# Finer waits, an earlier layer norm and another order of splits at the borders between four blocks of tokens

**Profile.** How to read it: one execution, slowest core, us unless ns; L and a number is a source line. 1 busy time by engine, 2 the same in 40 slices (tenths; PEclk the granted TensorE clock), 3 DMA queues, 4 the chain that set the end, 5 groups by cost and what they waited for, 6 DMA issues and landing times. The chain is left out here.

```text
span 2590.5 us, 33890 instructions
## 1 busy us (share of the span) xinstructions
PE 2530.7 (98%) x11184; PEld 2081.2 (80%) x11184; DVE 1655.8 (64%) x2533; ACT 971.6 (38%) x1304; POOL 1545.1 (60%) x1481
## 2 busy tenths in 40 slices
PE   6999999999999999999999999999999999999998
PEld 5788888888778888888777888888877888888886
DVE  7556655678756555567865556666866566655577
ACT  5433333334533333334443333332544333333342
POOL 3988897710287777761048777775105877777400
PEclk9999999999999999999999999999999999999999
DMA  5222322223111111121311111113221111121220
GB/s 178 90 106 97 114 105 73 74 97 130 49 66 49 49 57 57 67 107 55 142 51 59 51 57 57 65 49 114 90 98 57 57 57 49 49 73 49 97 91 33
DMA packets 66652, 198.36 MB, mean 77 GB/s; under 512 B 8118, under 2 KB 8630, under 8 KB 60150
## 3 DMA queue, kind: packets, MB, share of 16 engines
q1 hardware_dynamic: 66550, 197.12, 21.1%
HBM read 174.03 MB, written 23.07 MB: 76 GB/s over the span
## 5 line engine op out<-in xcount | busy, mean ns | idle before, releaser
L479 POOL TENSOR_TENSOR p_lo<-units,p_hi 128x512 fp32r<-128x512 f32 x256 | 381.1, 1509 | 330.1 <-ACT p_hi L998 330.1
L1362 DVE TENSOR_TENSOR act<-ps,act 128x512 f32<-128x512 f32 x576 | 389.9, 686 | 146.3 <-PE ps L556 132.3
L998 ACT ACTIVATE p_hi<-units 128x512 fp32r<-128x512 f32 x256 | 160.4, 628 | 646.1 <-DVE units L1368 462.1
L554 PE MATMUL ps<-p_hi,w_lo_c 128*128 128x512 f32 x1024 | 399.6, 390 | 0.0
L555 PE MATMUL ps<-p_lo,w_hi_c 128*128 128x512 f32 x1024 | 398.5, 389 | 0.0
L556 PE MATMUL ps<-p_hi,w_hi_c 128*128 128x512 f32 x1024 | 398.5, 389 | 0.0
L465 POOL TENSOR_TENSOR w_lo_a<-raw_a,w_hi_a 128x512 fp32r<-128x512 f32 (+1 forms) x256 | 294.8, 1184 | 166.1 <-ACT w_hi_a L895 165.9
L1395 DVE TENSOR_TENSOR acc<-ps,acc 128x512 f32<-128x512 f32 x480 | 311.5, 686 | 44.1 <-PE ps L556 43.5
L554 PE MATMUL ps<-z_hi,w_lo_a 128*128 128x512 f32 x768 | 302.9, 394 | 19.2 <-ACT units L963 11.7
L555 PE MATMUL ps<-z_lo,w_hi_a 128*128 128x512 f32 x768 | 301.2, 392 | 0.0
L556 PE MATMUL ps<-z_hi,w_hi_a 128*128 128x512 f32 x768 | 300.9, 392 | 0.0
(11 more groups left out here) (241 smaller groups left out, 4928.9 us busy)
## 6 DMA issues: line engine op xcount, KB each, us to landing
raw_a<-Wi_in SPq DMA_DIRECT2D x64, 512.0 KB, 3.2
raw_b<-Wi_in SPq DMA_DIRECT2D x64, 512.0 KB, 3.2
raw_c<-Wo_in SPq DMA_DIRECT2D x64, 512.0 KB, 3.6
wide<-g_in SPq DMA_DIRECT2D x8, 1024.0 KB, 5.9
w_hi_a<-pre_hi SPq DMA_DIRECT2D x8, 1024.0 KB, 4.8
w_lo_a<-pre_lo SPq DMA_DIRECT2D x8, 1024.0 KB, 6.9
w_hi_b<-pre_hi SPq DMA_DIRECT2D x8, 1024.0 KB, 4.7
w_lo_b<-pre_lo SPq DMA_DIRECT2D x8, 1024.0 KB, 6.9
```

The lines of the kernel that those rows point to most:

```text
L479: pool.tensor_tensor(p_lo[:, i, :], units[:, i, :], p_hi[:, i, :].bitcast(F32), ALU.subtract).then_inc(p_lo_ready, 1)
L554: pe.matmul(dst, w[1], v[0], start=first, stop=False)
L998: act.activation(p_hi[:, tile_at, :], units[:, tile_at, :], ACT.Copy).then_inc(p_hi_ready, 1)
L1362: dve.tensor_tensor(dst, ps[:, bank, :], other, ALU.add).then_inc(sum_ready, 1)
```

**Starting point.**

- median of 3 runs: 2591.57 us (2589.86 to 2591.95)
- profiled execution: 2592.36 us, span 2590.5 us
- TensorE (PE) matmuls: 2530.7 us busy, 98%
- TensorE weight loads (PEld): 2081.2 us, 80%
- VectorE (DVE): 1655.8 us, 64%
- GpSimd (POOL): 1545.1 us, 60%
- ScalarE (ACT): 971.6 us, 38%
- granted TensorE clock, mean: 0.994

**Reference program.**

```python
x = x + x @ W[category] + b[category]                     # layer 0
x = x + (x @ A.T) @ B.T + emb                             # layer 1, rank 16
# layer 2: an expert's FFN and a shared one, both D=512 -> 2048 -> 512, mixed by softmax weights of token 0
x = x + expert_out * w0 + share_out * w1                  # each: (gelu(x @ wi0) * (x @ wi1)) @ wo
# layer 3
ctx = causal_ema(x, tau_ctx)
gated = x * sigmoid(concat(x, ctx) @ Wg + bg)
mod = 0.5 + sigmoid(gelu(x @ Wn1 + bn1) @ Wn2 + bn2)
traces = [causal_ema(gated * mod[d], tau[d]) for d in range(2)]
temporal = sum_d traces[d] * softmax(blend)[d]
gate = sigmoid(temporal @ Wtemp + btemp)
soma = gelu(x @ Wsoma + bsoma)
out = (soma * gate) @ Wout
x = x + layernorm(out) * gamma + beta
```

**Modification.** TensorE waits for the low parts of u (`u_lo_ready`) and of the temporal traces (`tp_lo_ready`) tile by tile, inside the first group of products, where it waited for all four tiles before. In blocks that have a next one, VectorE does the four layer norms of the first half in front of the fourth trace of the second half, and ScalarE moves that trace's split between the next block's `z_tiles`. In `combos` the low parts of T1, T4 and z are subtracted as their inputs come, in another order, with ScalarE's high parts and TensorE's counts following. In the first pass of a block GpSimd makes the weight sums of both gate and up operands (`combine` 0 and 1) before its splits.

```diff
 # GpSimd, quad(q, side)
+                    first = isinstance(q, int) and q == 0
                     if not (isinstance(q, int) and q == NQ - 1):
                         combine(0, blk, q + 1)
-                    if not (isinstance(q, int) and q == 0):
+                    if first:
+                        combine(1, blk, q + 1)
+                    else:
                         down_rest(blk, q, side)
...
                     up_rest(0, blk, q + 1)
-                    if isinstance(q, int) and q == 0:
+                    if first:
                         down_rest(blk, q, side)
-                    combine(1, blk, q + 1)
+                    else:
+                        combine(1, blk, q + 1)
 # TensorE, up(): product X1 with T2, X2 with T3, later X1 with T4
-                    pe.wait_ge(t_lo_ready, blk * 10 + 5)
+                    pe.wait_ge(t_lo_ready, blk * 10 + 8)
...
-                    pe.wait_ge(t_lo_ready, blk * 10 + 7)
...
-                    pe.wait_ge(t_lo_ready, blk * 10 + 8)
+                    pe.wait_ge(t_lo_ready, blk * 10 + 9)
 # TensorE, temporal(h)
-                    pe.wait_ge(tp_lo_ready, per_tile + (h + 1) * KT)
...
                         for k in range(KT):
+                            if m == 0:
+                                pe.wait_ge(tp_lo_ready, per_tile + (h * KT + k + 1))
 # TensorE, out_rows(h)
-                    pe.wait_ge(u_lo_ready, per_tile + (h + 1) * KT)
...
                         for k in range(KT):
+                            if i == 0:
+                                pe.wait_ge(u_lo_ready, per_tile + (h * KT + k + 1))
 # ScalarE, parts
+            def z_part(m, blk):
+                act.wait_ge(z_ready, blk * (HV * KT) + KT + m + 1)
+                act.activation(tile(z_hi, m, 1), tile(acc[:, 1], m, 1), ACT.Copy).then_inc(t_hi_ready, 1)
+
             def early_combos(blk):
                 combo_part(T1, 0, blk)
                 combo_part(T1, 1, blk)
+
+            def mid_combos(blk):
                 combo_part(T4, 0, blk)
+                z_part(2, blk)
 
             def late_combos(blk):
-                for j, k in ((T2, 0), (T2, 1), (T3, 0), (T3, 1), (T4, 1)):
+                for j, k in ((T2, 0), (T3, 0), (T3, 1), (T2, 1), (T4, 1)):
                     combo_part(j, k, blk)
-                for m in (2, 3):
-                    act.wait_ge(z_ready, blk * (HV * KT) + KT + m + 1)
-                    act.activation(tile(z_hi, m, 1), tile(acc[:, 1], m, 1), ACT.Copy).then_inc(t_hi_ready, 1)
+                z_part(3, blk)
 # ScalarE, first copy of a block's first pass
-                        act.wait_ge(t_lo_ready, blk * 10 + 2)
+                        act.wait_ge(t_lo_ready, blk * 10 + 3)
 # ScalarE, end of a block
-                for m in range(1, KT):
+                for m in range(1, KT - 1):
                     temporal_part(1, m)
                 if nxt:
                     act.wait_ge(ln_in_done, blk * (HV * TT) + TT)
                     x_hi(1, blk + 1)
-                z2_beta(1)
-                if nxt:
-                    z_tiles(0, blk + 1)
+                    z2_beta(1)
+                    z_tiles(0, blk + 1, range(3))
+                    temporal_part(1, KT - 1)
+                    z_tiles(0, blk + 1, range(3, KT))
                     z_parts(blk + 1)
...
-                    z_tiles(1, blk + 1, range(KT), u_waits=per_tile + KT)
+                    z_tiles(1, blk + 1, range(2), u_waits=per_tile + KT)
                     early_combos(blk + 1)
+                    z_tiles(1, blk + 1, range(2, 3), u_waits=per_tile + KT)
+                    mid_combos(blk + 1)
+                    z_tiles(1, blk + 1, range(3, KT), u_waits=per_tile + KT)
                     late_combos(blk + 1)
 # VectorE, combos()
                 new(T1, 1, 1, z(1, 0))
+                low((T1, 0), (T1, 1))
                 arrived(2)
                 new(T3, 0, 2, z(0, 1))
                 new(T2, 0, 2, t_sum(T1, 0), 2)
                 last_sum(0, 4)
-                low((T1, 0), (T1, 1))
+                low((T4, 0),)
+                z_low(2)
                 arrived(3)
                 new(T3, 1, 3, z(1, 1))
                 new(T2, 1, 3, t_sum(T1, 1))
                 last_sum(1, 7)
-                low((T4, 0), (T2, 0), (T2, 1), (T3, 0), (T3, 1), (T4, 1))
-                for m in (2, 3):
-                    z_low(m)
+                low((T2, 0), (T3, 0), (T3, 1), (T2, 1), (T4, 1))
+                z_low(3)
                 for i in range(TT):
                     norm(i)
 # VectorE, end of a block
-                traces(1, 3, lambda: temporal_rest(1, 2))
                 if nxt:
                     x_lo(0, blk + 1)
-                    layer_norm(0, 0)
+                    for i in range(TT):
+                        layer_norm(0, i)
+                    traces(1, 3, lambda: temporal_rest(1, 2))
                     temporal_rest(1, 3)
-                    for i in range(1, TT):
-                        layer_norm(0, i)
                     x_lo(1, blk + 1)
```

More of the change, by code:

```diff
@@ L940, in _ @@
             early_combos(0)
+            mid_combos(0)
             late_combos(0)
```

**Estimate beforehand.** TensorE, busy 2530.7 of 2590.5 us, was taken to bound the kernel, so only its waits could be won. Terms of 17 us less about 2 gave 15 us, so 2577 us, range 2570 to 2586.

**After the run.** The edit saved 1.0% of the run time.

The kernel took 2564.9 us (2564.42 to 2566.33, four runs) against 2591.76 us before in the same comparison, a ratio of 0.9899 with a 95% interval of 0.9882 to 0.9916.

What follows compares the result with a forecast made beforehand.

Steps and rivals of the forecast that it cites:

- the swap as a cost: GpSimd's swapped sums fill an idle 1.87 us but may push the following 4.93 us split back about 1 us at a border.
- perhaps 2 of the 11.7 us: Copy at L963, behind GpSimd's sums and a weight split: earlier second layer norm frees GpSimd, taking perhaps 2 of 11.7 us.
- The wait for u by tile: First output row, four blocks: the 1.32 us wait falls away, last tile needed eight matmuls later; 5.3 us row goes.
- Layer norm in front of the fourth trace: Three borders: next block's first product gets its bank 1.65 us and a little more sooner, about 5 of 10.7 us.
- the forecast's strongest case against a gain: Fourth trace 7 to 8 us later holds the temporal product some 5 us at each of three borders; 2592 us remain.
- The earlier splits of the T parts: VectorE's idle 1.97 us used; second layer norm about 2 us sooner, most of the other 5 us on L1582.
- The start-up's term: Start-up: about 1 of the 5.3 us that TensorE waits on the T parts comes back.
- the terms other than the swap: Whole kernel: 5.3 + 5 + 4 + 2 + 1 = 17 us, less about 2 for pushed split and fourth trace.

**Why the direction was right and the size was not.**

The main cause of the measured 26.9 us is GpSimd's swap: making both weight sums of a block's second pass before the long splits. Put alone into the old kernel it took the time from 2590.99 to 2574.67 us, 16.3 us; the new kernel without it took 2580.36 us, so that all other parts together gave 10.6 us.

**The forecast counted the swap as a cost, and that step failed.** It said that the swap fills an idle 1.87 us of GpSimd and may push the next split back by about 1 us at a border. Both are so: TensorE waits 1.05 us for that split at the fourth block's start, and 1.20 us at the second's, where the split and a sum of VectorE end together. But the forecast, which itself put the copy at which TensorE waited 11.7 us behind GpSimd's sums, did not follow the swapped sum to who waits for it. In ScalarE's order of instructions the rounding of the second weights stood in front of the copy of the next pass. The rounding waited 2.62 to 2.69 us for the sum, and TensorE 2.85 to 2.98 us for the copy, at the start-up and at three borders. With the swap alone TensorE's wait for that copy fell from 11.7 to 0.3 us in total.

**The copy's wait was put down to the wrong work, and so "perhaps 2 of the 11.7 us" failed.** The forecast let an earlier layer norm shorten it, since GpSimd's splits for a block's first pass follow the layer norm. But TensorE waited for the copy of the gate half of the second pass: the waits' row names its tile, `units`, and the timeline shows the wait in the second pass and none in the first. With every part but the swap the wait was 11.7 us as before: the earlier layer norm gave nothing here.

**The half clock behind each wait was left out of the sum.** The same 11184 matmuls were busy 2530.7 us before and 2519.3 us after. Behind the 2.95 us wait at the fourth block's start the matmuls started 0.43 us apart, not 0.23, for some 14 matmuls (1999.00 to 2005.09 us), at a granted clock of 0.50 in the stretch from 2000 to 2004 us: 14 times 0.2 is 2.8 us, nearly as much as the wait. Behind all four waits 41 matmuls were slow, by estimate some 8 us (41 times 0.2) for the 11.7 us of waiting. With matmuls put into the four waits, which leaves the copy's chain as it was, the clock stayed at 1.00 and the kernel took 2584.96 us, 6.0 us less than before. The Trainium skill, "TensorE: Matmul & The Clock Gate", Part 1 on the clock gate, tells of two levels, 1.2 and 2.4 GHz, the lower for an idle TensorE. The trace agrees: the granted 0.50 and the nearly doubled distance of starts are the lower level.

**The wait for u by tile was right.** It was given 5.3 us, and its row went from 5.3 to 0.2 us. (The last tile is needed nine matmuls later, three tiles of three, where the forecast counted eight.) Of the four blocks the last kept nothing: there the second temporal product waits for layer norm's result, and that wait grew from 1.6 to 3.1 us.

**Layer norm in front of the fourth trace was right, and its feared price small.** About half of the 10.7 us for which TensorE waited for the banks of output rows lay at the rows of a block's first half. All of that went, as forecast (about 5 us). At the border ahead of the third block the low part of the fourth trace came 18.7 us behind the third trace's sum, where it came 10.1 us behind before. It holds the temporal product for 0.7 us in all, not for some 5 us a border, which was the forecast's strongest case against a gain.

**The earlier splits of the T parts were sized too high.** They were to let the second half's layer norm start sooner and take 4 of the other 5 us at the rows' banks. TensorE's wait there fell from 5.4 to 3.3 us, some 2 us.

**The start-up's term had the wrong sign.** About 1 us was to come back there; the wait for the T parts went from 5.3 to 8.1 us. The first product that reads T2 now waits for the eighth low part in place of the fifth, which can be a gain only where VectorE split the earlier ones in its idle time. Which of the reorderings in that stretch costs it was not tried apart. With the swap the copy's wait of 3.0 us behind it went at the start-up too, so that the two waits of the start-up together came out about even.

So the terms other than the swap, 17 us in the forecast before it took off 2 us, gave 10.6 us, and not all of it as forecast. In the profiled execution without the swap TensorE waited 7.7 us less than before, and was busy 4.7 us less, which no term had counted. Some of that is luck: the wait of 2.95 us at the start-up had no slow matmul behind it there, where a wait of 2.98 us had seven in the old kernel, and no run shows why. The swap, forecast as a loss of some 1 us a border, gave 16.3 us.

**What to carry to other kernels.**

When TensorE waits for a short copy, look at what stands in front of that copy in its own engine's order, and what that waits for on a third engine: the cause here was the place of four small GpSimd sums, two engines away. A part of a change that fills idle time is not to be priced by the idle time, but by who waits for what it makes. Count a TensorE wait of some 3 us with the half clock behind it where the trace shows one, which here added some 8 us (estimated above from 41 slow matmuls) to 11.7 us of waits; the drop shows as fewer matmuls in a fully busy stretch, 29 in place of 37 in 8 us.

**What was not expected of the hardware.**

48 matmuls whose results nobody reads, put into the four waits of about 3 us in the old kernel, made it faster by 6.0 us (2590.99 to 2584.96 us), as the granted clock stayed at 1.00 there.

A wait of one length does not always bring the half clock. In the last block the wait for layer norm's result is 3.1 us in the kernel after and in the one that has every part but the swap. TensorE's granted clock (the third figure from the right) where that wait ends and behind it, first without the swap, then in the kernel after:

```profile
2544.00:2552.00 8.00, 6.53 (x22) 5.22 (x23) 7.28 (x16) 1.23 (x2) 1.87 (x4) 0.79 0.23 89
```
```profile
2526.00:2532.00 6.00, 2.91 (x13) 2.13 (x12) 5.14 (x11) 3.08 (x5) 0.55 (x1) 1.00 0.00 0
2532.00:2538.00 6.00, 6.00 (x28) 4.92 (x28) 5.38 (x14) 0.69 (x1) 1.33 (x3) 1.00 0.31 117
```

The first fell to 0.79, the other stayed at 1.00. The borders of the old kernel differ in the same way: 0.81 and 0.76 at the first, 0.96 and 0.83 at the second, with waits of 2.88 and 2.85 us and 14 and 7 slow matmuls behind them. What decides it no run here shows.
